# A second buffer for the one-hots of an edge stage on one Trainium2 core

**Profiler page.** How to read it: one execution, slowest core, us unless ns; L and a number is a source line. 1 busy time by engine, 2 the same in 40 slices (tenths; PEclk the granted TensorE clock), 3 DMA queues, 4 the chain that set the end, 5 groups by cost and what they waited for, 6 DMA issues and landing times. The chain is left out here.

```text
span 2248.5 us, 64476 instructions
## 1 busy us (share of the span) xinstructions
PE 2145.8 (95%) x21698; PEld 1912.1 (85%) x21698; DVE 1810.9 (81%) x4202; ACT 1481.3 (66%) x4190; POOL 1535.3 (68%) x1622
## 2 busy tenths in 40 slices
PE   5969999999999999999999999999999999999997
PEld 4758888888888888888888888888888888888885
DVE  5748888888888888888888888888888888888877
ACT  3846666666666666666666666666666666666655
POOL 0257777777777777777777777777777777777726
PEclk9979999999999999999999999999999999999995
DMA  3533333333333333333333333333333333333319
GB/s 114 178 89 93 92 95 92 89 90 90 92 89 90 89 92 90 89 89 89 94 89 89 90 89 93 89 89 90 89 92 90 89 89 91 91 90 89 90 39 288
DMA packets 156092, 217.31 MB, mean 97 GB/s; under 512 B 32640, under 2 KB 128832, under 8 KB 156048
## 3 DMA queue, kind: packets, MB, share of 16 engines
q0 software_dynamic: 77392, 136.17, 22.3%
q1 hardware_dynamic: 78368, 79.81, 12.6%
q10 hardware_dynamic: 288, 0.85, 0.1%
HBM read 200.65 MB, written 16.06 MB: 96 GB/s over the span
## 5 line engine op out<-in xcount | busy, mean ns | idle before, releaser
L583 POOL DMA_INDIRECT gathered<-h_table,src_sb x1563 | 1477.6, 945 | 548.1 <-issue 405.8
L732 DVE TENSOR_TENSOR messages<-weights_ps,gathered 128x576 f32<-128x576 f32 (+2 forms) x1044 | 558.1, 595 | 0.0
L660 ACT ACTIVATE weighted_onehot<-onehot,edge_stream 128x64 f32<-128x64 f32 x2088 | 525.2, 336 | 1.6
L848 PE MATMUL sums_ps_a<-messages,weighted_onehot 128*64 128x160 f32 x6264 | 484.7, 304 | 0.0
L848 PE MATMUL sums_ps_b<-messages,weighted_onehot 128*64 128x160 f32 x6264 | 469.9, 299 | 0.0
L830 PE MATMUL weights_ps<-fc,hidden_parts 128*128 128x224 f32 x3132 | 413.2, 282 | 49.7 <-issue 43.8
L830 PEld LDWEIGHTS weights_ps<-fc,hidden_parts 128*128 128x128 f32 x3132 | 372.1, 193 | 77.7 <-issue 77.6
L848 PEld LDWEIGHTS sums_ps_a<-messages,weighted_onehot 128*64 128x64 f32 x6264 | 407.3, 137 | 30.1 <-issue 0.4
L848 PEld LDWEIGHTS sums_ps_b<-messages,weighted_onehot 128*64 128x64 f32 x6264 | 427.7, 137 | 0.1
L690 DVE TENSOR_TENSOR onehot<-hidden_ps,rel 128x384 f32<-128x384 f32 x261 | 145.4, 557 | 290.5 <-ACT weighted_onehot L660 284.1
L708 DVE TENSOR_TENSOR weighted_onehot<-weights_ps,onehot 128x512 f32<-128x512 f32 x522 | 332.8, 677 | 2.1 <-PE sums_ps_b L848 2.0
(11 more groups left out here) (96 smaller groups left out, 1545.9 us busy)
## 6 DMA issues: line engine op xcount, KB each, us to landing
edge_stream<-in_edge_stream SPq DMA_DIRECT2D x261, 204.0 KB
gathered<-h_table,src_sb POOLq DMA_INDIRECT x1563
xin<-in_x SPq DMA_DIRECT2D x24, 320.0 KB, 3.5
h_table<-rows POOLq DMA_DIRECT2D x24, 320.0 KB, 4.5
x_again<-in_x SPq DMA_DIRECT2D x24, 320.0 KB, 4.6
y<-out_rows SPq DMA_DIRECT2D x24, 320.0 KB, 4.0
dst_i<-in_dst SPq DMA_DIRECT2D x1, 783.0 KB, 6.7
src_sb<-in_src ACTq DMA_DIRECT2D x1, 783.0 KB, 6.7
```

Of the source, the lines that this page charges most:

```text
L583: pool.indirect_dma_start(b["rows"][:, slot, t, :], None, table[:, :], bass.IndirectOffsetOnAxis(ap=of, axis=0)).then_inc(b["rows_in"][slo ...
L660: last = act.activation(b["s"][:, n % 2, t, c, :], b["hot"][:, t, :], ACT.Copy, scale=b["est"][:, n % RING, at:at + 1])
L732: return dve.tensor_tensor(m[:, :, units, :], w[:, :, of:of + NV].unsqueeze(2).broadcast_to([P, STEP_TILES, count, NV]), ev[:, :, comps, : ...
L848: last = pe.matmul(out, lhs, rhs, start=start, stop=stop, skip_group_check=True)
```

**Old kernel.**

- median of 3 runs: 2249.05 us (2246.24 to 2249.28)
- profiled execution, its own time: 2250.51 us
- its span in the profile: 2248.5 us
- busy: TensorE / its weight loads: 2145.8 us (95%) / 1912.1 us (85%)
- busy: VectorE: 1810.9 us (81%)
- busy: GpSimd: 1535.3 us (68%)
- busy: ScalarE: 1481.3 us (66%)
- granted TensorE clock, mean; from 600 to 1000 us: 0.981; 1.00

**Reference program.**

```python
def reference(x, src, dst, edge_attr_4, edge_attr_64, node_vec1, ...):
    h = maximum(layernorm(x), 0.0)
    s, v = h[:, :64], h[:, 64:].reshape(n, 32, 3)
    h_s = s @ lin1_ws * a / sqrt(64);  h_v = einsum('nci,cd->ndi', v, lin1_wv) * a / sqrt(32)
    hid = silu(edge_attr_64 @ fc_w1 / 8);  w = hid @ fc_w2 / 8       # (edges, 224)
    w1, w2, w3, w4, w5 = split(w, [64, 128, 160, 192])
    es, ev = h_s[src], h_v[src];  e0, e1 = edge_attr_4[:, :1], edge_attr_4[:, 1:4]
    mid_s = concat([w1 * es * e0, w4 * einsum('eci,ei->ec', ev, e1) / sqrt(3)])
    mid_v = concat([(w2 * es) * e1, w3 * ev * e0, w5 * cross(ev, e1) / sqrt(2)])
    agg_s, agg_v = segment_sum(mid_s, dst), segment_sum(mid_v, dst)  # / sqrt(16)
    pre_s = sc_s + agg_s @ lin2_ws ...;  pre_v = sc_v + agg_v . lin2_wv ...
    return x + concat([silu(pre_s[:, :64]), sigmoid(pre_s[:, 64:]) * pre_v])
```

**Patch.** The tile of one-hots gets a second half. Step n writes and reads the half n % 2, and VectorE's wait ahead of the one-hots of a step asks for the weighings of two steps back, where it asked for those of the step before. The memory for it is 1,536 bytes per partition. The instructions, their order and their sizes are the same.

```diff
-        hot=sb("onehot", [P, STEP_TILES, SLOTS]),
+        hot=sb("onehot", [P, 2, STEP_TILES, SLOTS]),
...
                         last = act.activation(
-                            b["s"][:, n % 2, t, c, :], b["hot"][:, t, :], ACT.Copy,
+                            b["s"][:, n % 2, t, c, :], b["hot"][:, n % 2, t, :], ACT.Copy,
                             scale=b["est"][:, n % RING, at:at + 1])
...
             def onehots(i, n):
                 step = RING * i + n
-                if n >= 1:
-                    dve.wait_ge(b["s_ok"], 2 * step)
-                    dve.wait_ge(b["s_act_ok"], step)
+                if n >= 2:
+                    dve.wait_ge(b["s_ok"], 2 * step - 2)
+                    dve.wait_ge(b["s_act_ok"], step - 1)
                 dve.tensor_tensor(
-                    b["hot"][:, :, :],
+                    b["hot"][:, n % 2, :, :],
...
-                    b["hot"][:, 2 * p:2 * p + 2, :].unsqueeze(2).broadcast_to([P, 2, 4, SLOTS]), ALU.mult)\
+                    b["hot"][:, n % 2, 2 * p:2 * p + 2, :].unsqueeze(2).broadcast_to([P, 2, 4, SLOTS]), ALU.mult)\
                     .then_inc(b["s_ok"], 1)
```

**After the run.** Faster: a run takes 3.3% less time than it did.

The changed kernel takes 2174.26 us (2173.31 to 2174.76, 4 runs) where the kernel before took 2249.16 us: the ratio is 0.9669, with a 95% interval of 0.9653 to 0.9686. That is 75 us less.

A forecast was written before the change was run, and what follows sets the result against it. The prediction took half of 261 edge steps to end on VectorE's late one-hots, half on TensorE. Losing 0.67 us in each long step gave 2249 - 87 = 2162 us, TensorE's idle 2171; it said 2164, range 2152 to 2190.

The forecast's parts named there:

- Half the steps ended on VectorE: Edge stage: in every second step TensorE stands until VectorE has weighed its one-hots, steps of 8.17 and 7.50 us alternating.
- The wait moves and costs nothing: VectorE's 1.11 us wait ahead of the one-hots goes; some wait for the hidden layer returns, with 0.8 us of room.
- VectorE's own turn: VectorE's work in one edge step without the wait ahead of the one-hots: 7.83 - 1.11 = 6.72 us.
- The floor at 7.50 us, with two engines on it: Edge step after the change: TensorE's own work and GpSimd's six gathers each take 7.50 us, so nothing lower is possible.
- the sum: Half of the edge stage's 261 steps lose 0.67 us each, 87 us: 2249 - 87 = 2162 us.
- the forecast: The predicted time of the whole changed kernel: 2164 us, range 2152 to 2190.
- The other bound: TensorE's weight loads record 77.7 us of idle before the weight products; removing it would give 2171 us.
- The rival, slower gathers or slower VectorE: Gathers or VectorE's operations slow down; 0.34 us a step gives back all, 2249 us; same 0.03, slower 0.03.

**Why the prediction was right, and where its sum was too large.**

**The cause.** The kernel became faster because VectorE's one-hots no longer wait for ScalarE to finish reading those of the step before. With two buffers and that one wait put back, the kernel took 2249.68 us beside 2249.64 us of the kernel before, so without that one relaxed wait none of the 75 us is gained. With one buffer, and ScalarE's reading cut from 2.01 to 1.27 us instead, it took 2171.37 us. So the cause is the late release of the buffer; the second buffer is one way around it.

**Half the steps ended on VectorE: right.** The prediction read from the timeline that TensorE stood in every second step until VectorE had weighed its one-hots. The idle time of the weight loads ahead of the products went from 77.7 to 6.0 us. The alternation can be read from the kernel before, whose ScalarE begins its weighings behind a copy of the turned sums, and whose weight products begin at 1007.74, 1015.91, 1023.41 and 1031.42:

```profile
1008.41 2.01 ACT L660 ACTIVATE weighted_onehot<-onehot,edge_stream 128x64 f32<-128x64 f32 x8
...
1010.63 0.56 DVE L690 TENSOR_TENSOR onehot<-hidden_ps,rel 128x384 f32<-128x384 f32 x1 [1.27 <-ACT weighted_onehot L660]
...
1011.30 0.17 DVE L697 COPY weights_ps<-edge_stream 128x24 f32<-128x24 f32 x1
...
1011.54 0.56 DVE L736 TENSOR_TENSOR messages<-weights_ps,gathered 128x384 f32<-128x384 f32 x1
...
1016.04 2.02 ACT L660 ACTIVATE weighted_onehot<-onehot,edge_stream 128x64 f32<-128x64 f32 x8
...
1018.28 0.56 DVE L690 TENSOR_TENSOR onehot<-hidden_ps,rel 128x384 f32<-128x384 f32 x1 [0.98 <-ACT weighted_onehot L660]
...
1018.95 0.18 DVE L697 COPY weights_ps<-edge_stream 128x24 f32<-128x24 f32 x1
...
1019.04 0.55 DVE L736 TENSOR_TENSOR messages<-weights_ps,gathered 128x384 f32<-128x384 f32 x1
...
1022.02 1.27 DVE L708 TENSOR_TENSOR weighted_onehot<-weights_ps,onehot 128x512 f32<-128x512 f32 x2
...
1024.08 2.01 ACT L660 ACTIVATE weighted_onehot<-onehot,edge_stream 128x64 f32<-128x64 f32 x8
...
1031.42 1.57 PE L830 MATMUL weights_ps<-fc,hidden_parts 128*128 128x224 f32 x12 [0.26 <-issue]
```

From the start of ScalarE's weighings, over the one-hots and VectorE's next turn, to TensorE's products it takes 7.50 us (1008.41 to 1015.91). Where ScalarE begins 0.67 us behind TensorE's products, the next ones come 8.17 us behind. While TensorE stands, ScalarE goes on, and so begins only 0.13 us behind the products at 1015.91. The chain takes 7.37 us this time (1016.04 to 1023.41), 0.13 and 7.37 are 7.50 us, and TensorE has no stall. VectorE is only just in time: it has weighed at 1023.29, 0.12 us ahead of the products, where in the long step it is 0.10 us (1015.81 to 1015.91). So a short step has no room to spare on either engine, and each stall pays for the step after it. This reading is worked out from the rows; the experiments bear out its first link, the end of ScalarE's weighings.

**The wait moves and costs nothing: right, though more of it came back.** The prediction expected part of VectorE's wait back at the hidden layer. It came back nearly in full: 290.5 us ahead of the one-hots went to 0.1 us, and 53.1 us ahead of the subtractions grew to 289.6 us. There the next products are unhurt, since VectorE's weighings end 0.96 us ahead of them, and 0.78 us in one step of four. VectorE's own turn, which the prediction put at 6.72 us, takes about 6.4 us (7.50 less the 1.11 of wait): the 6.72 still held the 0.20 us a step that VectorE had waited for the hidden layer already.

**The floor at 7.50 us, with two engines on it: right.** The prediction held that TensorE's own work is 7.50 us a step and that GpSimd's six gathers are too, with no wait but the issue. That wait it read too simply: in the kernel before, GpSimd did wait for VectorE at the first gather of most steps, 0.98 us at one where it is 0.30 us otherwise, and 548.1 us of idle in all fell to 480.7 us with the change. The floor itself holds. With 0.67 us of TensorE's work left out of the changed kernel the time fell by 6 us only, and VectorE then waited for gathered rows in each step. With the sixth gather left out it stayed at 2174.61 us. With both left out it fell to 2000.2 us, in steps of 6.835 us, which is TensorE's 7.505 less the 0.67 left out. Either cut alone would have looked like proof that its engine doesn't matter.

**The size of the gain: the sum was too large by 12 us, the forecast by 10.** The prediction took one long step, 8.17 us, for all the long ones, and charged 0.67 us to every second step, 87 us in all. The starts over the whole stage show 8.16 and 8.01 us in turn, so that the stalls are 0.66 and 0.51 us, and a cycle of four steps is 31.18 us: 7.795 us a step and not 7.83. Against 7.505 us that is 74 us. The rows that were read hold two steps, and only one of the two kinds of long step. The other bound, the 77.7 us of idle on the page, stood in the prediction and gives 2171 us; it sums all the stalls as they are, and I put less weight on it than on a step that I had picked.

The rows of the kernel before also show where the 0.15 us between the two kinds lie. The chain from ScalarE's weighings to the products takes 7.50 us in the step of 8.17 us, and 7.34 us (1024.08 to 1031.42) in the one of 8.01 us. In the first of them VectorE's messages begin 0.24 us behind the start of its copy of the attributes (1011.30 to 1011.54), where it is 0.09 us otherwise (1018.95 to 1019.04). That later start comes once in four steps, and the loop's body has four steps; what makes it isn't shown. It is in the changed kernel too:

```profile
1007.66 0.17 DVE L697 COPY weights_ps<-edge_stream 128x24 f32<-128x24 f32 x1
...
1007.91 0.56 DVE L736 TENSOR_TENSOR messages<-weights_ps,gathered 128x384 f32<-128x384 f32 x1
...
1010.91 1.28 DVE L708 TENSOR_TENSOR weighted_onehot<-weights_ps,onehot 128x512 f32<-128x512 f32 x2
```

Here VectorE has weighed at 1012.19, still 0.78 us ahead of the products at 1012.97, and the later start costs nothing.

**The rival, slower gathers or slower VectorE: not seen.** A gather's mean is 945 ns before and after. The timelines have VectorE's one-hots at 0.55 us beside ScalarE's weighings in the changed kernel, and at 0.56 us behind them in the kernel before.

The Trainium skill, on the page "SBUF — State Buffer", section "A bandwidth-pool intuition that's wrong (but worth ruling out)", tells of a DMA issued by GpSimd that took some 3100 ns beside a VectorE copy where it took 620 ns alone. Here the gathers don't show such a hold: their mean is 945 ns with VectorE busy 82% of the span, and 946 ns at 90% in the kernel with both cuts. VectorE's work in these kernels is mostly operations of two inputs, with one copy of 24 elements a step, so they are no test of a gather beside a long copy.

The Trainium skill, on the page "Perfetto Trace Analysis", section "Optimization Strategy", says that the same gap repeating on the engine that should be saturated can mean too few buffers. The trace agrees: TensorE's gap came in every second step, and a second buffer ended it; so did a shorter reading of the one buffer.

**What to carry to other kernels.**

A wait for a buffer costs only the part by which it exceeds the room behind it, so price it at the engine that stands at its end, over a whole cycle of the stage, and not from the waiting engine's idle total (290 us here, of which 75 were to be had) nor from one step. A shorter reading of the buffer can do what a second buffer does, as it did here. Before planning the next gain, look for a second engine at the same pace: here both TensorE and the gathers had to lose work before the step stayed below 7.50 us.

**What the runs showed of the hardware.**

A gather of 128 rows keeps GpSimd for 0.945 us, and the next follows 0.30 us later, 1.25 us from one start to the next. With six a step that is the pace; with five GpSimd waits for a buffer once in a step, and a gather still takes 0.945 us. ScalarE's activations of 64 elements take 0.25 us each in a row (eight in 2.01 us) and those of 128 elements 0.32 us each (four in 1.27 us), so that twice the elements cost about a quarter more. Twelve matmuls of the weight products last 1.58 us and six 0.91 us, so that leaving out half of them is worth 0.67 us and not 0.79 us. The step bears this out: it fell from 7.505 to 6.835 us once the gathers no longer held it.
